# A graph layer on one core: ScalarE's logarithm and exponential move ahead of its copy of projected rows, and VectorE's last row statistic ahead of the placed one-hots in the last groups

## The edit

On ScalarE, the logarithm and the exponential of group g now come ahead of the copy of the first half of group g-2 (`keep`); before, they came behind it. On VectorE, in steps g with g-3 at or past HANDED (steps 39 to 48, those in which VectorE has no copy of projected rows), the eighth of the group's row statistics now comes ahead of the one-hots of the places (`e_one`); before, it came behind them in every step. The copies and operations are the same ones, and all waits stay with them.

```diff
         def dense(g):
             return 0 <= g <= ND
 
+        def handed(g):
+            return g >= HANDED
+
...
                     moments(g, 0, EG - 1)
-                if dense(g - 3) and g - 3 < HANDED:
+                    if handed(g - 3):
+                        moments(g, EG - 1, EG).then_inc(sn_stats, 1)
+                if dense(g - 3) and not handed(g - 3):
                     keep(g - 3)
                 if ranked:
                     place(g)
-                if dense(g):
+                if dense(g) and not handed(g - 3):
                     moments(g, EG - 1, EG).then_inc(sn_stats, 1)
                 if ranked:
                     put(g)
...
                 if dense(g2):
                     turn(1)
-                    keep()
                 if dense(g):
                     b, parts = g % GB, parts_of(g)
                     act.wait_ge(sn_var, 2 * g + 2)
...
                     act.wait_ge(sn_ln, g + 1)
                     act.activation(n_rstd[0:parts, b, :], n_ln[0:parts, b, :], ACT.Exp,
                                    scale=-0.5).then_inc(sn_rstd, 1)
+                if dense(g2):
+                    keep()
                 if dense(g1):
                     norm(4, EG)
-                if dense(g2) and g2 >= HANDED:
+                if dense(g2) and handed(g2):
                     keep_last()
```

## The computation

```python
def layernorm(x, eps=1e-5):
    m = mean(x, axis=-1); v = var(x, axis=-1)
    return (x - m) / sqrt(v + eps)

h = maximum(layernorm(x), 0)                      # 50000 x 128
q = (h[src] @ qW).reshape(-1, 4, 32)
k = (h[dst] @ kW).reshape(-1, 4, 32)
v = (h[dst] @ vW).reshape(-1, 4, 32)
e = exp(clip(sum(q * k, axis=-1), -10, 10))       # edges x 4 heads
att = e / (segment_sum(e, src)[src] + 1e-8)
out = x + segment_sum((att[:, :, None] * v).reshape(-1, 128), src)
```

## Baseline

| | |
|---|---|
| time, median of 3 runs | 961.77 us (961.41 to 961.95) |
| profiled execution: its time, its span | 963.9 us, 962.2 us |
| busy share of the span: PE, DVE, ACT, POOL | 90%, 92%, 84%, 70% |
| busy in 150 to 200 us: PE, DVE, ACT, POOL | 46.94, 49.69, 46.66, 33.49 us of 50.00 |
| busy in 230 to 255 us: PE, DVE, ACT, POOL | 23.89, 24.86, 24.87, 17.09 us of 25.00 |
| granted TensorE clock in both stretches | 1.00 of full speed |

### One profiled run, no edit

One profiled execution on the slowest core, in us unless ns is written; L12 is line 12 of the kernel. 1 busy time (PEld: TensorE's weight loads), 2 busy tenths in 40 slices (PEclk: granted clock), 3 DMA queues, 4 the chain that ended last, 5 costly groups with the idle time before them and its releaser, 6 DMA issues.

```text
span 962.2 us, 26821 instructions
## 1 busy us (share of the span) xinstructions
PE 865.5 (90%) x6056; PEld 732.8 (76%) x6056; DVE 889.6 (92%) x3111; ACT 804.2 (84%) x2450; POOL 668.8 (70%) x964
## 2 busy tenths in 40 slices
PE   4999999999965999998999999999999999999997
PEld 1677777777754888877888878888887888888886
DVE  8999999999988899999999989999999888888887
ACT  2999999999993888888888888888888888888885
POOL 3766666666623777777777777777777777777772
PEclk9999999999995999999999999999999999999998
DMA  3788888888853566666666666666666666666663
GB/s 116 245 295 291 285 298 284 295 288 292 297 216 117 143 177 174 168 169 173 170 172 167 165 172 170 168 171 168 171 170 166 181 173 175 172 173 174 171 176 95
DMA packets 199471, 188.60 MB, mean 196 GB/s; under 512 B 21585, under 2 KB 172489, under 8 KB 199415
## 3 DMA queue, kind: packets, MB, share of 16 engines
q1 hardware_dynamic: 183063, 154.43, 51.9%
q0 software_dynamic: 16352, 33.52, 14.6%
HBM read 110.98 MB, written 76.89 MB: 195 GB/s over the span
## 4 chain that ended last, share of the span: by engine, by line
issue 29%; POOL 23%; PE 22%; DVE 10%; ACT 9%; DMA 5%; POOLq 0%; ACTq 0%; DVEq 0%
POOL a_h L920 23%; PE p_q L785 7%; PE p_rank L741 6%; DMA a_h<-h_rows,a_idx 5%; ACT n_h L705 3%; ACT n_q L694 3%; PE p_hT L773 2%; PE p_tab L762 2%; PE p_rank L1103 1%; ACT a_off L1043 1%; ACT n_hT L689 1%; DVE t_left L844 1%; PE p_q L1076 1%; DVE t_slots L841 1%; PE p_tab L1094 1%
## 5 line engine op out<-in xcount | busy, mean ns | idle before, releaser
L920 POOL DMA_INDIRECT a_h<-h_rows,a_idx x495 | 475.7, 961 | 150.9 <-issue 143.5
L1037 ACT ACTIVATE a_T<-p_tab 128x512 f32<-128x512 f32 x256 | 152.8, 597 | 64.9 <-PE p_tab L1097 53.9
L1076 PEld LDWEIGHTS p_q<-a_res,a_hot 128*98 128x98 f32 x1024 | 139.4, 165 | 35.2 <-DVE a_mean L991 9.7
L1076 PE MATMUL p_q<-a_res,a_hot 128*98 128x132 f32 x1024 | 159.2, 278 | 7.7 <-DVE a_res L997 5.5
L1043 ACT ACTIVATE a_off<-iota_f,place_col 128x98 f32<-128x98 f32 x512 | 161.9, 367 | 4.8 <-DVE place_col L938 4.8
L705 ACT ACTIVATE n_h<-n_x,n_bias,n_rstd 128x128 f32<-128x128 f32 (+1 forms) x392 | 160.3, 481 | 0.4 <-POOL n_bias L594 0.4
L1086 PE MATMUL p_hT<-a_q,a_T 98*128 98x128 f32 x1024 | 157.2, 276 | 0.7 <-ACT a_T L1037 0.7
L1094 PE MATMUL p_tab<-ident,a_h 128*128 128x128 f32 x512 | 104.8, 286 | 45.6 <-DMA a_h<-h_rows,a_idx 33.3
L1086 PEld LDWEIGHTS p_hT<-a_q,a_T 98*128 98x128 f32 x1024 | 136.1, 192 | 1.6 <-ACT a_T L1037 1.1
L1103 PE MATMUL p_rank<-kv_w,a_T 128*128 128x256 f32 x512 | 132.6, 382 | 0.0
L1103 PE MATMUL p_tab<-kv_w,a_T 128*128 128x256 f32 x512 | 131.7, 380 | 0.0
(11 more groups left out here) (124 smaller groups left out, 1541.2 us busy)
## 6 DMA issues: line engine op xcount, KB each, us to landing
a_q<-q_rows SPq DMA_DIRECT2D x256, 98.0 KB
a_x<-in_x SPq DMA_DIRECT2D x255, 98.0 KB
out<-a_out SPq DMA_DIRECT2D x255, 98.0 KB
n_x<-in_x SPq DMA_DIRECT2D x48, 512.0 KB, 4.2
h_rows<-n_h SPq DMA_DIRECT2D x48, 512.0 KB, 5.0
q_rows<-n_q SPq DMA_DIRECT2D x48, 512.0 KB, 5.7
a_h<-h_rows,a_idx POOLq DMA_INDIRECT x495
n_x<-in_x SPq DMA_DIRECT2D x1, 384.0 KB
```

What stands on the lines that cost most here:

```text
L920: pool.indirect_dma_start(a_h[:, b, j, :], None, h_dram, bass.IndirectOffsetOnAxis(ap=columns_now[:, at + j:at + j + 1], axis=0)).then_inc ...
L1037: act.activation(a_T[:, bh % 2].rearrange("p a b -> p (a b)"), p_aT[bh % 2][:], ACT.Relu).then_inc(sa_Tc, 1)
L1076: last = pe.matmul(p_sum[0:BUCKET, j * W:(j + 1) * W], a_hot[:, bp, j, :], a_res[:, c, j, :], start=True, stop=True)
```

## Measured

New time over old: 1.0019, so close to no change.

| | before | after |
|---|---|---|
| time, median of 22 runs each | 962.81 us (961.41 to 965.11) | 965.01 us (963.47 to 967.21) |
| ratio, with its 95% interval | | 1.0019 (1.0013 to 1.0024) |
| span of the profiled execution | 962.2 us | 962.9 us |
| VectorE busy, whole span | 889.6 us | 883.1 us |
| start of the last `e_count` | 271.14 us | 272.85 us |

The kernel became slower by 0.19%, which is 1.8 us (the two medians differ by 2.2 us). The first stage hands over to the second one 1.89 us later, which is the size of the loss. The two profiled spans differ by only 0.7 us: from the first `a_h` to the end it took 661.7 us in the trace of before and 660.5 us in the one of after, and 660.4 to 662.3 us in the eight traces of this document, whose second stages are the same.

What follows compares the result with a forecast made beforehand. Up to group 38 a TensorE-ScalarE loop of 5.42 us a group bounds the first stage; in the last groups ScalarE is full. 961.77 + 0.44 (later copy) + about 0.3 (near tie) = 962.5 us, range 960.8 to 965.5.

Steps and rivals of the forecast that it cites:

- the steady state: First stage up to group 38: the period stays at 5.42 us, with no change to 0.03 us a group.
- the 0.44 us that gave the forecast its sign: Last groups, ScalarE full: copy 0.44 us later (267.60 to 268.04), TensorE and last e_count follow, +0.44 us at the end.
- the 0.3 us that it added without a working: Sum of the forecast: about 0.3 us added to the time for the near tie of the two loops.
- The period of 5.42 us is a floor: Up to group 38: TensorE-ScalarE loop from p_q to its next turn takes 5.42 us; the change takes nothing out.
- VectorE's `e_one` loses its stall of 0.25 us: VectorE beside GpSimd: e_unit starts some 0.4 us sooner, so e_one should take 0.41 us, not 0.66.
- Earlier statistics and the later copy cancel: Up to group 38: statistics about 0.45 us earlier, just enough to keep the copy from slipping from 174.85 to about 175.3.
- the longer loop: Loop e_count, statistics, n_var, exponential, n_q, p_q, p_rank, e_count: 10.84 us for two groups, again 5.42 each.
- Swapping a statistic with `e_one` leaves `e_put` where it was: VectorE, last groups: putting the statistic ahead of e_one does not move e_put, so it adds 0 us.
- Strongest case for slower: e_one keeps its stall, long loop takes 11.1 us per two groups, 0.13 us in 38 groups: 967 us; slower overall 0.24.

## Afterwards

### Why the prediction held in its range, and which steps of it missed

The kernel became 0.19% slower (ratio 1.0019, 1.0013 to 1.0024), about 1.8 us. The prediction said 962.5 us from 961.77, so 0.7 us more, with no change beyond 0.2% the likeliest. It had the steady state right, and the size of the loss too small by more than half. That it had the direction, and that the loss stayed within 0.2%, was partly luck: the 0.44 us that gave the forecast its sign are not paid on their own in the full change, and of the losses that were paid it had at most the 0.3 us that it added without a working.

**The main cause.** ScalarE's copy of the first half of the projected rows now stands behind the logarithm and the exponential, and the logarithm waits for the variance. For the first group that has a copy, `n_var` ends at about 28.6 us, so the copy starts at 29.07 in place of 28.06 us. The copy releases TensorE's next projection, the loop of copy and projection runs at its floor of 5.42 us a group, and the 1.01 us stay to the end of the stage. With the new order in this one step alone and all else as before, the distance was 1.00 to 1.10 us at every one of the 49 copies, the second stage began 1.08 us later, and the ratio of the times was 1.0014 (1.0005 to 1.0023). The ends of the two spans of groups added 0.46 us each: TensorE has less to do there, and the old order lets the copy come 0.45 us early, which the new one forgoes, as its logarithm waits 0.35 us for `n_var`. With the new order at these two steps alone the last copies came 1.81 us later. Smaller steps of the same kind, of 0.14, 0.11 and 0.13 us, follow the first copy and the two ends, and 0.56 us came back at two groups (last section).

**Step by step.**

- *The period of 5.42 us is a floor that the change can't lower.* Right. `e_count` came 5.42 us apart in both kernels, and TensorE idled 0.30 us for the copy, after 0.29.
- *VectorE's `e_one` loses its stall of 0.25 us, as GpSimd's `e_unit` starts sooner.* Right, and worth nothing. `e_one` went from 0.66 to 0.41 us; `e_unit` started 0.08 us behind the end of `e_hot` in place of 0.43. In the last groups (steps 39 to 46) `e_one` was held up before and after, and went from 1.26 to 0.70 us. VectorE was 6.5 us less busy over the whole kernel, and in each group of the middle it waited 0.16 us for TensorE instead. The Trainium skill, in "SBUF — State Buffer", section "Who interferes with whom", says that a VectorE instruction with two inputs in SBUF contends with a GpSimd instruction that reads SBUF, and, in the section "SBUF: two separate sides", that whichever of the two starts first has their shared pair of ports for its whole instruction while the other blocks. The trace agrees: before, where `e_one` was held up it ended 0.27 to 0.28 us after `e_unit`, both where it had started 1.51 us behind the start of `e_unit` (it took 0.66 us) and where it had started 0.91 us behind it (1.26 us).
- *Earlier statistics and the later copy cancel: the longer loop, through the statistics and the exponential, also takes 5.42 us a group.* Right. The sum of 10.84 us for two groups was given without its parts. From the trace of before it comes to 10.83: 6.57 us from the start of `e_count` at 173.67 us to the end of its group's `n_var`, 0.48 to the copy, and 4.25 from a copy to the next `e_count` (174.85 to 179.10 us), less the stall of 0.25 and the 0.22 us that VectorE had in hand. In steady state the logarithm started 0.03 us after the end of `n_var` and the copy 0.45 us after that, with no time lost per group. With the new order in eleven steps in the middle of the stage the distance rose once, by 0.44 us, and then stood still for seven copies.
- *The step that failed: nothing was charged for getting into that steady state.* The prediction compared two periods, but the earlier statistics come only after the first late copy. Its price stood in the trace of before: in the first step with a copy, `n_var` ended at 28.61 us and the copy had started at 28.06. The ends of the spans, the other places where the steady state breaks, weren't looked at either. The prediction had 0.3 us, without a working, for the two loops being nearly tied, in place of 1.01 + 0.14 + 0.46 + 0.11 + 0.46 + 0.13 us, less 2 x 0.28 us, which is 1.75 us.
- *0.44 us in the last groups, where ScalarE is full and the copy comes later by the logarithm and the exponential.* Right only by itself: with the new order from step 39 on alone the last `e_count` came 0.38 us later (0.42 us against the 0.04 us by which that run was ahead). In the full change it isn't a term of its own: the copies were 1.75 us late at group 36 and 1.71 us at group 44, so the delay of the copy was already in the stage from the first copy on, and is not paid a second time.
- *Swapping a statistic with `e_one` leaves `e_put` where it was.* Wrong in the last step. `e_put`, which reads the result of `e_one`, starts 0.51 to 0.53 us behind the start of `e_one` in either order, and before the change the statistic ran in that time. From the last `e_count` to the last `e_put` it took 3.61 us after and 3.43 before; with VectorE's swap alone 3.60. It costs 0.18 us, and 1.71 + 0.18 gives the 1.89 us by which the second stage began later.
- *Strongest case for slower: `e_one` keeps its stall, and 0.13 us in each of 38 groups makes it 967 us.* It did not happen, as `e_one` did lose its stall. The time came out slower by single delays.

### What to carry to other kernels

When two orders of a pipelined stage have the same period, compare them where the pipeline fills, where its pattern breaks and where it drains: a delay that enters a loop at its floor is paid once and is not won back while the loop sets the pace (1.01 us at the first of 49 copies was 1.10 us at the last). In one run here a later break of the pattern did give a part back, as an engine that was less late set the pace there. A move ahead of a release (here the copy that lets TensorE go on) has to be priced by when its new predecessor's input is ready in the first step, not in the steady one. And an independent instruction between a producer and its consumer on the same engine can be free, as the 0.2 us of the statistic were here; before one moves it, that wait has to be looked at.

### What was not expected of the hardware

In the old order ScalarE's copies at 82.41 and at 164.00 us came 0.28 us late, and the same two groups did so in each run that had the old order there. The profile writes their idle time, 0.63 us in place of 0.35, as a wait for TensorE's `p_q`, but the rows of the kernel before say otherwise. The late copy, and then one on time:

```profile
80.98 1.06 PE L785 MATMUL p_q<-q_w,n_hT 128*128 128x128 f32 x8
82.41 0.60 ACT L694 ACTIVATE n_q<-p_q 128x512 f32<-128x512 f32 x1 [0.63 <-PE p_q L785]
...
179.12 1.06 PE L785 MATMUL p_q<-q_w,n_hT 128*128 128x128 f32 x8
180.28 0.60 ACT L694 ACTIVATE n_q<-p_q 128x512 f32<-128x512 f32 x1 [0.35 <-PE p_q L785]
```

The matmuls take 1.06 us both times, and the copy starts 1.43 us behind their start in place of 1.16. TensorE's signal to ScalarE was on time too: it stands at 82.05 us, 0.29 us behind the start of the last matmul, as in the group before. So the 0.28 us lie on ScalarE, between the signal and the copy. The two copies are 256 instructions apart in ScalarE's record. In the new order other instructions stand at these places, the delay doesn't show, and the change gave back 0.56 us in all. Its cause stays open. The name behind an idle time is the last release before it; when that release came has to be compared with the start.

In one trace, that of the run with the new order in the middle, TensorE's clock was granted at 0.50 of full speed from 23.62 to 27.03 us, four matmuls took 1.91 us in place of 1.03, and the groups behind came 0.51 us later. A shift of that size in one trace is thus no evidence by itself, and the granted clock has to be compared first. The staircase is trusted because it begins at the first changed copy in each kernel that has ScalarE's new order somewhere.
